# Node attention's weighted values: turned through DRAM in 32x32 squares instead of by TensorE

**Profiler page.** The page is one execution under the profiler, slowest core; times in us unless marked ns, Lnnn a source line. Parts: engine busy times, 40 slices in busy tenths (PEclk is TensorE's granted clock), DMA queues, the critical chain, the costliest instruction groups (busy, mean ns, idle before and its releaser), DMA issues. The chain is left out here.

```text
span 3411.8 us, 61442 instructions
## 1 busy us (share of the span) xinstructions
PE 3284.4 (96%) x21584; PEld 2926.9 (86%) x21584; DVE 2271.8 (67%) x5757; ACT 1506.8 (44%) x4136; POOL 1485.2 (44%) x1125
## 2 busy tenths in 40 slices
PE   6999999999999999999999559999999999999997
PEld 5899999999999999999999548888888888888886
DVE  4688888888888888888888634444444444444443
ACT  4566666666666666666666511111111111111110
POOL 1255555555555555555555233333333333333334
PEclk8899999999999999999999879999999999999999
DMA  3122323232322222232322241111111111111110
GB/s 115 44 72 74 77 72 76 71 76 72 76 75 72 72 76 75 72 78 69 82 69 60 93 114 38 44 43 46 47 45 47 49 46 43 46 49 49 49 50 25
DMA packets 521788, 217.48 MB, mean 64 GB/s; under 512 B 385472, under 2 KB 465344, under 8 KB 521536
## 3 DMA queue, kind: packets, MB, share of 16 engines
q1 hardware_dynamic: 521536, 214.24, 23.9%
HBM read 148.14 MB, written 66.06 MB: 63 GB/s over the span
## 5 line engine op out<-in xcount | busy, mean ns | idle before, releaser
L626 PE MATMUL proj_ps<-matrices 128*128 128x256 f32 (+1 forms) x2560 | 805.9, 315 | 7.4 <-DVE matrices L940 6.9
L628 PE MATMUL proj_ps<-matrices 128*128 128x256 f32 (+1 forms) x2560 | 781.6, 305 | 0.0
L627 PE MATMUL proj_ps<-matrices 128*128 128x256 f32 (+1 forms) x2560 | 781.4, 305 | 0.0
L1383 ACT ACTIVATE hid<-hid_ps,b_c 128x512 f32<-128x512 f32 x256 | 176.6, 690 | 1170.1 <-PE hid_ps L1330 1170.1
L1423 DVE CAST hid_hi<-hid 128x512 fp32r<-128x512 f32 x256 | 156.2, 610 | 732.7 <-ACT hid L1383 732.7
L626 PEld LDWEIGHTS proj_ps<-matrices 128*128 128x128 f32 x2560 | 489.5, 191 | 41.2 <-issue 8.8
L628 PEld LDWEIGHTS proj_ps<-matrices 128*128 128x128 f32 x2560 | 489.7, 191 | 22.2
L627 PEld LDWEIGHTS proj_ps<-matrices 128*128 128x128 f32 x2560 | 490.2, 191 | 16.4
L830 ACT ACTIVATE probs<-quad_ps,neg_max 128x256 f32<-128x256 f32 x1024 | 469.7, 485 | 75.8 <-DVE neg_max L966 66.8
L1328 PE MATMUL hid_ps<-z_t_hi,matrices 128*128 128x512 f32 x1024 | 399.2, 390 | 33.5 <-DVE z_t_lo L1403 33.5
L966 DVE CUSTOM_DVE_ANT_0 quad_ps<-quad_ps,mask 128x256 f32<-128x256 f32 x1024 | 402.0, 458 | 13.2 <-POOL mask L518 8.3
(11 more groups left out here) (108 smaller groups left out, 6704.1 us busy)
## 6 DMA issues: line engine op xcount, KB each, us to landing
pe<-x SPq DMA_DIRECT2D x32, 512.0 KB, 3.6
pe_rows<-pe SPq DMA_DIRECT2D x32, 512.0 KB, 2.8
pe_again<-pe_rows SPq DMA_DIRECT2D x32, 512.0 KB, 3.7
node_rows<-rows SPq DMA_DIRECT2D x64, 256.0 KB, 2.9
z_blocks<-node_rows SPq DMA_DIRECT2D x64, 256.0 KB, 4.4
z<-node_rows SPq DMA_DIRECT2D x16, 1024.0 KB, 7.0
xr<-x SPq DMA_DIRECT2D x16, 1024.0 KB, 8.0
out<-xr SPq DMA_DIRECT2D x64, 256.0 KB, 2.0
```

Of the source, the lines that this page charges most:

```text
L626: mm(out, stat_hi, mov_hi, start=first, stop=False)
L627: mm(out, stat_hi, mov_lo, start=False, stop=False)
L628: return mm(out, stat_lo, mov_hi, start=False, stop=last)
```

**Timings so far.**

- time, median of 3: 3412.38 us (3410.02 to 3413.77)
- profiled execution: own time, span: 3413.72 us, 3411.8 us
- TensorE matmuls busy: 3284.4 us, 96%
- TensorE weight loads busy: 2926.9 us, 86%
- VectorE busy: 2271.8 us, 67%
- ScalarE busy: 1506.8 us, 44%
- GpSimd busy: 1485.2 us, 44%
- DMA packets, under 512 B of them: 521788, 385472
- HBM read, written: 148.14 MB, 66.06 MB

**Task.**

```
h = relu(layernorm(x))                       # x: 32 graphs x 256 rows x 512, f32; adj: 32 x 256 x 256
eq, nk, nv = lin(h, n2e_q), lin(h, n2e_k), lin(h, n2e_v)
edge = ln(attn(eq, nk, nv, adj.T) + h) * norm1_g + norm1_b      # 8 heads of 64: edge attention (att 1)
nq, ek, ev = lin(h, e2n_q), lin(edge, e2n_k), lin(edge, e2n_v)
node = ln(h + attn(nq, ek, ev, adj)) * norm2_g + norm2_b        # node attention (att 2)
out = x + ln(node + lin(gelu(lin(node, ffn_w1)), ffn_w2)) * norm3_g + norm3_b   # hidden width 2048
```

**Change tried.** In all node halves but the last (31 of 32; `heads_by_pe` is false for them) VectorE turns each pair's `heads_t` (128 x 256) in squares of 32x32 into `heads_b`, SyncE stores it in a DRAM tensor, and after the fourth pair four copies bring the squares back at their places in `rows`. The scaling by the inverse sums is done there by GpSimd. TensorE's transposes of these pairs and VectorE's scaled evictions are gone; edge halves and the last node half keep them. `rows` is laid out by row tiles now, so that a store of rows is one DMA instead of two; `heads_part` is gone, and ScalarE writes its half of a pair straight into `heads_t`. For a node half VectorE's `row_moments` stand in quad 1 of the following half instead of quad 0, and in edge halves that follow one GpSimd's `split_turned` stands ahead of `row_power` and `normalise`.

```diff
+def heads_by_pe(pos):
+    att, batch = place_of(pos)
+    return att == 1 or pos == 2 * B - 1
...
@@ SyncE
+            def store_pair(half, p):
+                if half.by_pe:
+                    return
+                sp.wait_ge(s_heads_b, half.pair0 + p + 1)
+                at_least(sp, s_rows_loaded, (half.same_before - 1) * 16 * (P // BLOCK))
+                sp.dma_start(heads_rows[half.same_before % 2, p * P:(p + 1) * P, :], heads_b[:, :])\
+                    .then_inc(s_heads_stored, 16)
+
+            def load_rows(half):
+                if half.by_pe:
+                    return
+                sp.wait_ge(s_heads_stored, (half.pair0 + PAIRS) * 16)
...
+                src = heads_rows[half.same_before % 2, :, :].rearrange("(c i) (t g j) -> g i t c j", i=BLOCK, t=NT, j=BLOCK)
+                for g in range(P // BLOCK):
+                    sp.dma_start(rows[half.slot][g * BLOCK:(g + 1) * BLOCK, :, :].rearrange("i t (c j) -> i t c j", j=BLOCK),
+                                 src[g]).then_inc(s_rows_loaded, 16)
...
             def half(h):
+                if h.before is not None:
+                    store_pair(h.before, PAIRS - 1)
+                    load_rows(h.before)
                 if h.att == 2:
...
                     sp.dma_start(pe_again[:, :, :], peeled_rows[bass.ds(h.batch * N, N), :].rearrange(
                         "(t p) d -> p t d", p=P)).then_inc(s_pe_again, 16)
+                    store_pair(h, 0)
...
                         load_x(h.batch + 3, 1 - h.par)
+                    store_pair(h, 1)
                     if h.turn is not None:
                         store_edge(h.before)
                         load_blocks(h.turn)
+                    store_pair(h, 2)
...
                     if h.ahead:
                         store_pe(h.batch + 1, 1 - h.par)
+                    store_pair(h, 0)
                     if h.turn is not None:
                         load_blocks(h.turn)
+                    store_pair(h, 1)
+                    store_pair(h, 2)
                     store_node(h.before)
@@ GpSimd
+            def scale_rows(h):
+                pool.wait_ge(s_rows_loaded, (h.same_before + 1) * 16 * (P // BLOCK))
+                pool.wait_ge(s_inv, (h.pos + 1) * QUADS)
+                for t in range(NT):
+                    r = rows[h.slot][:, t, :].rearrange("p (h d) -> p h d", h=H)
+                    pool.tensor_tensor(r, r, inv_sums[h.slot][:, t, :].unsqueeze(2).to_broadcast([P, H, HD]), ALU.mult)\
+                        .then_inc(s_scaled, 1)
...
                 if h.before is not None:
                     residual(h.before)
+                    if h.att == 1 and h.turn is not None and not h.before.by_pe:
+                        split_turned(h.turn)
                     row_power(h.before)
                     normalise(h.before)
+                    if h.att == 1 and h.turn is not None and h.before.by_pe:
+                        split_turned(h.turn)
                 if h.att == 2 and h.ahead:
                     x_power(h.batch + 3)
-                if h.att == 1 and h.turn is not None:
-                    split_turned(h.turn)
@@ TensorE
-                    if q or h.before is not None:
-                        transpose_heads(h if q else h.before, (2 * q - 2) % PAIRS)
-                        transpose_heads(h if q else h.before, (2 * q - 1) % PAIRS)
+                    late = h if q else h.before
+                    if late is not None and late.by_pe:
+                        transpose_heads(late, (2 * q - 2) % PAIRS)
+                        transpose_heads(late, (2 * q - 1) % PAIRS)
@@ ScalarE
-                at_least(act, s_heads_t, pair)
+                wait_heads_t_free(act, pair)
...
-                    last = act.activation(heads_part[own, :], heads_ps[p % 2][other, a * N:(a + 1) * N], ACT.Copy)
+                    last = act.activation(heads_t[p % 2][own, :], heads_ps[p % 2][other, a * N:(a + 1) * N], ACT.Copy)
@@ VectorE
                 last.then_inc(s_heads_t, 1)
+                if not h.by_pe:
+                    dve.wait_ge(s_heads_t, pair + 1)
+                    at_least(dve, s_heads_stored, (h.pair0 + p) * 16)
+                    dve.transpose(heads_b[:, :], heads_t[p % 2][:, :]).then_inc(s_heads_b, 1)
...
                     if q == 1 and h.att == 1 and h.turn is not None:
                         turn_blocks(h.turn)
+                    if q == 1 and h.before is not None and not h.before.by_pe:
+                        row_moments(h.before)
...
-                        if u % QUAD < 2 and late is not None:
+                        if u % QUAD < 2 and late is not None and late.by_pe:
                             head_rows(late, (2 * q - 2 + u % QUAD) % PAIRS)
                     side_splits(h, q, 1)
-                    if q == 0 and h.before is not None:
+                    if q == 0 and h.before is not None and h.before.by_pe:
                         row_moments(h.before)
```

More of the change, by code:

```diff
@@ L117, in slot_of, with place_of, heads_before @@
     return att
+def place_of(pos):
+    if pos == 0 or pos == 2 * B - 1:
+        return (1, 0) if pos == 0 else (2, B - 1)
+    return (1, (pos + 1) // 2) if pos % 2 else (2, pos // 2 - 1)
+def heads_by_pe(pos):
+    att, batch = place_of(pos)
+    return att == 1 or pos == 2 * B - 1
+def heads_before(pos, by_pe):
+    return sum(heads_by_pe(i) == by_pe for i in range(pos))
 class Half:
@@ L139, in __init__ @@
         self.is_before_last = att == 2 and isinstance(batch, int) and batch == B - 2
+        self.by_pe = heads_by_pe(pos)
+        self.same_before = heads_before(pos, self.by_pe)
+        self.pair0 = self.same_before * PAIRS
 class Side:
@@ L243, in attention_part @@
         probs_t_lo = nc.alloc_sbuf_tensor_at("probs_t_lo", [P, QUAD, NT, N], F32R, offset=shared)
-        heads_part, heads_t = sb("heads_part", [P, N]), [sb(f"heads_t{i}", [P, N]) for i in range(2)]
-        rows = {a: sb(f"rows{a}", [P, PAIRS, NT * P]) for a in (1, 2)}
+        heads_t, heads_b = [sb(f"heads_t{i}", [P, N]) for i in range(2)], sb("heads_b", [P, N])
+        rows = {a: sb(f"rows{a}", [P, NT, D]) for a in (1, 2)}
         bv_row = {a: sb(f"bv{a}_row", [P, D]) for a in (1, 2)}
@@ L251, in attention_part @@
         sums = {a: sb(f"sums{a}", [P, NT, H]) for a in (1, 2)}
-        inv_sums = sb("inv_sums", [P, NT, H])
+        inv_sums = {a: sb(f"inv_sums{a}", [P, NT, H]) for a in (1, 2)}
         x_stats, row_stats = sb("x_stats", [P, NT, BN_S]), sb("row_stats", [P, NT, BN_S])
@@ L303, in attention_part @@
         s_heads_t = sem("heads_t_ready")
+        s_heads_b = sem("heads_blocks_turned")
+        s_heads_stored = sem("heads_blocks_stored")
+        s_rows_loaded = sem("rows_loaded")
+        s_scaled = sem("rows_scaled")
         s_rows_ps = sem("rows_transposed")
@@ L316, in attention_part, with wait_heads_t_free, wait_heads_ps_free @@
         edge_rows = nc.dram_tensor("edge_rows", [N, D], F32).ap()
+        heads_rows = nc.dram_tensor("heads_rows", [2, D, N], F32).ap()
         HALVES = 2 * len(WEIGHTS)
         CH = DC // 2
-        stage = [rows[a][:, :, :].rearrange("p (c a) n -> p c (a n)", c=CH) for a in (1, 2)]
+        assert CH == NT
+        stage = [rows[a][:, :, :] for a in (1, 2)]
+        def wait_heads_t_free(engine, pair):
+            if pair < 2:
+                return
+            pos, p = (pair - 2) // PAIRS, (pair - 2) % PAIRS
+            done = s_rows_ps if heads_by_pe(pos) else s_heads_b
+            engine.wait_ge(done, heads_before(pos, heads_by_pe(pos)) * PAIRS + p + 1)
+        def wait_heads_ps_free(engine, pair):
+            if pair < 2:
+                return
+            pos, p = (pair - 2) // PAIRS, (pair - 2) % PAIRS
+            if heads_by_pe(pos):
+                engine.wait_ge(s_rows, heads_before(pos, True) * PAIRS + p + 1)
+            else:
+                engine.wait_ge(s_heads_t, pair - 1)
         def v_parts(slot, t, lo):
@@ L376, in store_node @@
                 hold(sp, s_passed["sp"])
[L377 to L381, removed]
+                sp.dma_start(node_rows[bass.ds(half.batch * N, N), :].rearrange("(t p) d -> p t d", p=P),
+                             rows[half.slot][:, :, :]).then_inc(s_node, 16)
+            def store_pair(half, p):
+                if half.by_pe:
+                    return
+                sp.wait_ge(s_heads_b, half.pair0 + p + 1)
[4 more added lines that the diff above has]
+                if half.by_pe:
+                    return
+                sp.wait_ge(s_heads_stored, (half.pair0 + PAIRS) * 16)
+                if half.att == 2:
+                    at_least(sp, s_node, half.batch * 16)
+                else:
+                    at_least(sp, s_edge_stored, (half.batch - 1) * 16)
+                src = heads_rows[half.same_before % 2, :, :].rearrange("(c i) (t g j) -> g i t c j", i=BLOCK, t=NT, j=BLOCK)
+                for g in range(P // BLOCK):
```

(47 more changed lines are left out.)

**Outcome.** The edit cost 4.8% of the run time.

The changed kernel takes 3575.3 us (median of 4 runs, 3566.04 to 3587.11) against 3411.39 us for the kernel before beside it: ratio 1.0482, 95% interval 1.0441 to 1.0522, slower by 164 us.

A forecast was written before the change was run, and what follows sets the result against it. TensorE's gapless matmuls were taken to bound the attention part: 27 us of transposes saved would give 3385 us, but a 1.4 us wait less 0.87 saved loses 0.5 us per batch, 16 us over 31: 3428 us, range 3384 to 3468.

The forecast's parts named there:

- Eight transposes gone from TensorE, 0.87 us per graph, 27 us in all: Attention's node halves: removing eight 128x128 transposes saves TensorE 0.87 us in each of 31, giving 3385 us if nothing waits.
- The blocks issued near 1052.3 and landed near 1057.6: Edge half, SyncE's queue: pair store and read-back delay the peeled rows' blocks, issued at 1050.3 before, wanted by VectorE at 1056.6.
- TensorE waits 1.8 us, perhaps 1.4 as other slack shifts: Edge half, group 7's first product: k_lo of group 5 ends near 1061.8, needed at 1060.0; net loss 0.5 us per batch.
- Nothing for the clock: Attention part: the forecast had no term for a lower TensorE clock after waits.
- VectorE is otherwise even: Attention part: VectorE swaps one scaled eviction for one turn of a pair, so its remaining work was taken as unchanged.
- The way to the other side, 25 of 27 us kept: Edge halves: store and read-back take 2 us less, VectorE finds blocks in time; 3388 us; chance of faster 0.31.

**Why the prediction was wrong.**

The prediction said slower, 3428 us with 3468 at the most, and 3575.3 us came. The main cause is the wait that it named, at about twice the size, and a lower clock behind it that it put at nothing. Once per graph TensorE stands ahead of the first product of group 7 of the projections until VectorE has made `k_lo` of group 5 (the low parts of the keys), which empties the PSUM bank that group 7 writes. VectorE makes it late because it first waits for the blocks of the peeled rows (`h` of the reference, read back to be transposed), whose load SyncE issues late, and then does the node moments. The changed kernel's waits, from the trace between 300 and 1900 us (engine, line, releaser: us in total, times, longest):

```profile
PE proj_ps L726 <- DVE k_lo L1051: 89.7, 34, 4.7
...
DVE turned L1138 <- DMA blocks<-pe_rows: 71.0, 26, 4.2
```

With both things in front of `k_lo` undone (no read-back of the node rows, and the moments behind the four low parts of the probabilities) the kernel took 3426 us and that TensorE wait was 10.2 us. So about 150 of the 164 us came with these two things, by the difference of the two kernels.

The two halves of the cause add up and aggravate each other. Differences to the kernel before (the kernels of the second row leave the attention's share of the node rows out):

| | moments ahead of k_lo | moments behind probs_lo |
|---|---|---|
| four copies read back, as in the change | 163.9 us | 78.0 us |
| no read-back | 59.3 us | 12.7 us |

Moving the moments saves 86 us with the copies and 47 without; leaving out the copies saves 105 us with the moments in place and 65 without. Neither is the cause by itself: they stand in a row ahead of the same product, and most of the waits that they make have the lower clock behind them.

Point by point. One edge half of each trace was read in detail ("the half read"); medians and means are over the 23 to 28 edge halves between 200 and 1960 us of a trace. Times of the changed kernel's half are on the clock of the kernel before: 17.67 us is taken off, so that both halves start their scores at 1035.95 us.

- *Eight transposes gone from TensorE, 0.87 us per graph, 27 us in all.* The place and the count are right. In no run did the saving show. In the kernel without read-back and with late moments, the transposes of the probabilities lost 0.53 us per edge half in the mean (2.17 us for fifteen intervals instead of 1.64) and 1.25 us in the half read, as they waited for late exponentials.
- *The blocks issued near 1052.3 and landed near 1057.6.* Measured 1054.3, and VectorE had them at 1059.8. That the store of the peeled rows came at 1049.1 and 1049 was foreseen is in part luck. The last node pair was ready 1.2 us later than taken (1043.8 against 1042.6), its store and the four issues took 4.5 us instead of 5.4, and the peeled rows themselves were ready only at 1048.2, which the prediction had at the place of before. The failed term is the time from this store to the blocks' issue, taken as 3.2 us from the rows of before: it was 5.2 us with the squares of the read-back in flight beside it. The median landing of this store is 4.0 us in the changed kernel and 2.8 before.
- *TensorE waits 1.8 us, perhaps 1.4 as other slack shifts.* This term was taken at about half its size. The wait was 3.56 us in the half read, and TensorE was idle 3.9 us per graph. The further 2.2 us by which the blocks were late account for the miss: `k_lo` was done at 1064.1 where 1061.8 was foreseen. TensorE itself came to the product 0.65 us later than before, at 1060.69, which shortens the wait and is lost time all the same.
- *Nothing for the clock.* This step was missing. TensorE's granted clock, 1.00 in the middle of the attention part before, was 0.96 after; behind one wait of 4.75 us it stood at 0.50, and three products took 1.42 us instead of 0.70. It was under 1.00 behind 22 of the 26 waits of 2.2 to 4.75 us. Of the 6.7 us per graph that must be explained (5.8 lost in the middle of the trace and 0.87 saved), 3.9 are idle time and the remaining 2.8 are matmuls that ran longer; that is worked out as a difference. Of these 2.8, 1.8 are due to the lower clock (busy time times the missing share of the clock, summed over windows of 1 us through ten graphs: 18.3 us); the last 1.0 stays open. The Trainium skill, page "TensorE: Matmul & The Clock Gate", section "Part 1: The HAM clock gate", says of the clock that "the default state is throttled, and activity releases the throttle"; the trace agrees, 0.50 after the wait and 1.00 again once products had run.
- *VectorE is otherwise even.* Its busy time is (2286.8 against 2271.8 us), but its order is not: a pair's turn of 0.45 us and, in 14 of the 28 edge halves from 200 to 1960 us, a wait of up to 0.96 us for the edge blocks (0.69 in the half read) now stand ahead of the maxima that open the edge half. That made exponentials, the store of the peeled rows and the blocks late in turn. The prediction took the peeled rows' readiness from the rows of before.
- *The way to the other side, 25 of 27 us kept.* It would have needed the last pair's store and the read-back to take 2 us less than added up. They took 0.9 us less, but the pair was ready 1.2 us later and 2.0 us were added between the store of the peeled rows and the blocks.

Issuing the copies behind the store of the peeled rows, still ahead of the blocks, took 3543.6 us: the four copies then needed 3.5 us of SyncE's queue in the median instead of 2.8, and the blocks gained about 1.1 us. Reading the same bytes back in stretches of 4 KB, which leaves them in the wrong places, took 3508.5 us, so 66 us are due to pieces of 128 bytes: a copy landed in 2.6 us instead of 3.1, and the four took 1.7 us of the queue instead of 2.8. The Trainium skill, page "DMA: Bandwidth & Descriptors", section "Specifications", gives at least 512 B as the size for line rate; the shorter landing, 2.6 against 3.1 us, goes that way.

What stays open: the last 40 us (12.7 above before and the 27 not gained). By the trace of the kernel without read-back and with late moments, about 16 us of them are the late exponentials (an estimate from the mean of 23 halves) and 10 us are what is left of the wait for `k_lo`; 14 have no account. Behind the late exponentials stand VectorE's own turn of a pair, 0.45 us in every half, and edge blocks that come late in some: the second pair's store stands ahead of the edge rows' store in SyncE's queue, which went out 2.3 us after its rows were ready and 0.1 us in the kernel before. No run moved either, so their shares are not separated.

**What to carry to other kernels.**

Work taken from the engine that sets the pace is only won if nothing that replaces it stands in front of that engine's next input. Here eight transposes worth 0.87 us per graph were paid with four small-piece copies and a moved 1.9 us of VectorE's work, both ahead of one operand that had about 1 us of slack. Before such a change, list the operands with slack under the size of what is added, add the delays that stand in a row ahead of each, take a landing time under load and not alone, and price the lower clock: here it stood behind 22 of 26 waits of 2.2 to 4.75 us.

**What the runs showed of the hardware.**

- A 512 KB store that landed in a median of 2.8 us took 4.0 us with four copies of 128 KB in 128-byte pieces issued some 3.8 us ahead of it (median), and 4.3 us with the same bytes in stretches of 4 KB; in the half read, the time from its issue to that of the loads that wait for it grew from 3.2 to 5.2 us.
- The issue of four such copies took 2.80 us of SyncE's queue in the median when they stood ahead of the 512 KB store, and 3.51 us right behind it (4.77 in the half read); in stretches of 4 KB and ahead of the store it took 1.71 us.
- TensorE's granted clock was 0.50 after a wait of 2.81 us, of 3.57 us and of 4.75 us, and stayed at 1.00 after one of 3.56 us. Under the lower clock three products took 1.42 us instead of 0.70, so such a wait cost more than its own length.
